# Start of a two-hop graph kernel: block 0 in halves, inputs regrouped, casts moved between engines and ahead of evictions

**Profiler page.** The page is one execution under the profiler, slowest core; times in us unless marked ns, Lnnn a source line. Parts: engine busy times, 40 slices in busy tenths (PEclk is TensorE's granted clock), DMA queues, the critical chain, the costliest instruction groups (busy, mean ns, idle before and its releaser), DMA issues.

```text
span 254.0 us, 2996 instructions
## 1 busy us (share of the span) xinstructions
PE 230.0 (91%) x1090; PEld 193.4 (76%) x1090; DVE 168.9 (66%) x331; ACT 62.5 (25%) x73; POOL 107.7 (42%) x115
## 2 busy tenths in 40 slices
PE   0599999968999999998599999999999999999943
PEld 0588888856888888887488888888888888867722
DVE  0389999984779032978449249779699275248663
ACT  2697786614002022000204130040040040020001
POOL 1121243589000016000702879889798747204240
PEclk9999999997999999999799999999999999999995
DMA  4988987885489412794081310412200100100040
GB/s 150 346 267 279 293 260 225 252 293 147 153 287 398 126 49 110 231 360 174 1 303 73 96 60 10 139 26 71 79 17 10 26 5 5 16 0 13 10 72 3
DMA packets 16406, 34.51 MB, mean 136 GB/s; under 512 B 4084, under 2 KB 10386, under 8 KB 16396
## 3 DMA queue, kind: packets, MB, share of 16 engines
q1 hardware_dynamic: 14620, 31.86, 37.3%
q0 software_dynamic: 1776, 2.53, 5.1%
HBM read 33.68 MB, written 0.71 MB: 135 GB/s over the span
## 4 chain that ended last, share of the span: by engine, by line
PE 48%; DVE 21%; DMA 20%; issue 5%; SPq 2%; ACT 1%; POOL 1%; DVEq 0%
PE ps L331 47%; DMA a_ring<-in_adj 16%; DVE picked L511 6%; DVE b_lo L447 4%; DMA row_vec<-vec_dram 3%; DVE b_hi L447 2%; DVE b_scale L398 1%; DVE at_hi L409 1%; DMA vec_dram<-in_rows 1%; DVE q L417 1%; SPq L209 1%; POOL at_lo L694 1%; DVE b_hi L423 1%; ACT b_hi L265 1%; PE ps L379 1%
## 5 line engine op out<-in xcount | busy, mean ns | idle before, releaser
L331 PE MATMUL ps<-b_hi,at_hi 128*128 128x512 f32 (+4 forms) x396 | 105.7, 375 | 7.0 <-POOL at_lo L694 3.8
L331 PE MATMUL ps<-b_lo,at_hi 128*128 128x512 f32 (+3 forms) x330 | 90.7, 374 | 0.0
L331 PE MATMUL ps<-b_hi,at_lo 128*128 128x512 f32 (+3 forms) x330 | 90.3, 372 | 0.0
L331 PEld LDWEIGHTS ps<-b_hi,at_hi 128*128 128x128 f32 (+1 forms) x396 | 70.0, 189 | 21.1 <-issue 6.8
L331 PEld LDWEIGHTS ps<-b_hi,at_lo 128*128 128x128 f32 (+1 forms) x330 | 58.6, 189 | 10.8
L331 PEld LDWEIGHTS ps<-b_lo,at_hi 128*128 128x128 f32 (+1 forms) x330 | 58.6, 188 | 10.9
L707 POOL DMA_INDIRECT picked<-y_dram,top_at x44 | 47.2, 1072 | 30.3 <-DVE top_at L562 14.0
L511 DVE SCALAR_TENSOR_TENSOR picked<-a_ring,row_vec 128x1354 bf16<-128x1354 f32 (+1 forms) x22 | 34.5, 1570 | 24.6 <-DMA a_ring<-in_adj 11.6
L694 POOL TENSOR_TENSOR at_lo<-at_raw,at_hi 128x768 fp32r<-128x768 f32 x7 | 13.8, 1965 | 69.0 <-ACT at_hi L294 69.0
L288 ACT ACTIVATE q<-ps,d 128x1354 f32<-128x1354 f32 x10 | 13.9, 1393 | 115.0 <-PE ps L331 101.0
L625 DVE SCALAR_TENSOR_TENSOR h<-picked,coef,h 128x64 f32<-128x64 f32 (+1 forms) x44 | 13.0, 294 | 26.6 <-DMA picked<-y_dram,top_at 25.2
(11 more groups left out here) (84 smaller groups left out, 105.9 us busy)
## 6 DMA issues: line engine op xcount, KB each, us to landing
a_ring<-in_adj SPq DMA_DIRECT2D x27, 677.0 KB, 5.3
at_raw<-in_adj_t SPq DMA_DIRECT2D x7, 768.0 KB, 7.9
at_raw<-in_adj_t SPq DMA_DIRECT2D x24, 128.0 KB, 4.0
row_vec<-vec_dram SPq DMA_DIRECT2D x3, 677.0 KB, 3.8
a_ring<-in_adj_tail SPq DMA_DIRECT2D x2, 677.0 KB, 4.1
picked<-y_dram,top_at POOLq DMA_INDIRECT x44, 2.5
a_ring<-in_adj SPq DMA_DIRECT2D x1, 391.4 KB
q<-in_xw_t POOLq DMA_DIRECT2D x1, 354.5 KB, 7.7
```

Of the source, the lines that this page charges most:

```text
L331: mm = nc.tensor.matmul(ps[0:w, base + c:base + c + cw], left[:, b, k, 0:w], right[:, k, c:c + cw], start=(k == 0 and n == 0), stop=(k == ...
```

**Timings so far.**

| what | before |
|---|---|
| median of three runs (lowest to highest) | 256.06 us (253.44 to 256.58) |
| profiled execution: its own time, its span | 255.81 us, 254.0 us |
| mean granted clock of PE over the span | 0.972 |
| busy over the span: PE, DVE, ACT, POOL | 230.0, 168.9, 62.5, 107.7 us |
| busy from 20 to 50 us: PE, DVE, ACT, POOL | 30.0, 29.9, 22.5, 11.6 us |
| DMA rate, whole span and from 20 to 50 us | 135 GB/s, about 260 GB/s |
| chain that ended last, by engine | PE 48%, DVE 21%, DMA 20%, issue 5% |

**Task.**

```python
def laplacian(A):
    dinv = 1.0 / sqrt(sum(A, axis=-1))
    return A * dinv[:, None] * dinv[None, :]
t = sigmoid(theta)                        # two numbers
S = laplacian(A)
S = eye(N) + t[0] * S + t[1] * (S @ S)
S = laplacian(S)
S = S * (rank of each entry in its row < 4)    # keep the four largest of a row
y = (S @ x) @ W.T + b
out = layernorm(x + y)                    # over the 64 columns, eps 1e-5
```

**Modification.** Block 0 of A's rows is loaded in two halves. ACT sums the first half and DVE the second; ACT then scales the last 330 columns and the first 512, and DVE the 512 between them, and PE takes the three column chunks in that order. The transposed pair of block 0, the identity, theta and the mask come in one load (`first`); the other pairs come from an array in which each block's two tiles lie side by side (`pairs`). The products for y come after block 0 instead of before it, with x's transpose on partitions 0 to 63 for five tiles and 64 to 127 for six. The high parts of the pairs for tiles 0 and 1 are cast by ACT (block 0's by POOL) and no longer by DVE. Of the second pair only tile 2 is still loaded a block at a time, and POOL casts it; tile 3 is one whole load like the later tiles, issued ahead of the ring loads that follow, and ACT casts it. For every tile from 3 on, ACT's cast is put ahead of the eviction of the tile two before. PE does the products of the high parts for both tiles before it waits for the low ones, and does the last three blocks for tile 0 first and then for tile 1.

```diff
+        at_raw = at_flat[:, :].rearrange("p (b k i) -> p b k i", b=2, k=K)
+        pair_raw = at_flat[:, :].rearrange("p (k b i) -> p k b i", k=K, b=2)
+        picked = keep[:, 0:PICKED].rearrange("p (s j c) -> p s j c", s=GS, j=TOP)
+        first_pair = keep[:, PICKED - 256:PICKED].rearrange("p (b i) -> p b i", b=2)
+        ident = keep[:, PICKED:PICKED + 128]
+        th_sb = keep[:, PICKED + 128:PICKED + 130]
+        tail_mask = keep[:, PICKED + 130:PICKED + 132]
+        xt_sb = q[:, 0, 0:XW]
+        wt_sb = q[:, 0, XW:XW + C]
...
-        y_ps = ps[:, 2 * SET:2 * SET + T * C]
+        y_ps = [ps[:, 2 * SET:2 * SET + Y_SPLIT * C], ps[:, 2 * SET + BANK:2 * SET + BANK + (T - Y_SPLIT) * C]]
...
-            def load_pair(m, k):
-                if m:
-                    sp.wait_ge(pair_hi[0], k + 1)
-                    sp.wait_ge(pair_lo[0], lows(k))
-                sp.dma_start(at_raw[:, :, k, :], adj_t[m:m + 2, :, k, :].rearrange("b p i -> p b i")
-                             ).then_inc(pair_in[k], 16)
+            def load_pair(k):
+                sp.dma_start(at_flat[:, 256 * k:256 * k + 256], pairs[k]).then_inc(pair_in[k], 16)
+
+            def load_third(k):
+
+                if k:
+                    sp.wait_ge(pair_hi, k)
+                    sp.wait_ge(pair_lo, lows(k))
+                sp.dma_start(pair_raw[:, k, 0, :], adj_t[2, :, k, :]).then_inc(third_in[k], 16)
 
             def load_at(m):
-                sp.wait_ge(lo_tail, m - 3)
+                sp.wait_ge(lo_tail, max(m - 3, 1))
                 sp.dma_start(at_raw[:, m % 2, :, :], adj_t[m]).then_inc(at_in[m % 2], 16)
...
-            for k in range(K + RING):
+            sp.dma_start(a_ring[:, 0, 0:HALF], adj[0:128, 0:HALF]).then_inc(half_in[0], 16)
+            sp.dma_start(a_ring[:, 0, HALF:N], adj[0:128, HALF:N]).then_inc(half_in[1], 16)
+            sp.dma_start(keep[:, PICKED - 256:PICKED - 256 + FIRST], first).then_inc(first_in, 16)
+            for k in range(1, RING):
                 load_a(k)
-                if k == 0:
-                    sp.dma_start(th_sb, theta.partition_broadcast(128)).then_inc(th_in, 16)
+                load_pair(k)
+                if k == 2:
+                    sp.dma_start(q[:, 0, 0:XW + C], xw_t).then_inc(xw_in, 16)
+            sp.dma_start(tail_ones, tail_diags).then_inc(const_in, 16)
+            for k in range(RING, K + RING):
+                load_a(k)
                 if k < K:
-                    load_pair(0, k)
-                if k == 0:
-                    sp.dma_start(const_sb[:, :], consts).then_inc(const_in, 16)
-                if k >= RING:
-                    load_pair(2, k - RING)
+                    load_pair(k)
+                load_third(k - RING)
             spread(0)
+            load_at(3)
             for n in range(K + RING, K + T):
                 load_a(n)
...
             def row_sum(k):
-                act.wait_ge(a_in[k % RING], 16 * (k // RING + 1))
+                act.wait_ge(a_in[k % RING], 16 * loads_of(k))
 
                 nc.scalar.activation(b_hi[:, k, :], a_ring[:, k % RING, :], ACT.Copy,
                                      accum_out=rowsum[:, k:k + 1]).then_inc(rs_ready, 1)
 
-            act.wait_ge(th_in, 16)
+            def pair_high(k):
+                act.wait_ge(pair_in[k], 16)
+                nc.scalar.activation(at_hi[:, :, k, :], pair_raw[:, k, :, :], ACT.Copy).then_inc(pair_hi, 1)
+
+            act.wait_ge(half_in[0], 16)
+            nc.scalar.activation(b_hi[:, 0, 0:HALF], a_ring[:, 0, 0:HALF], ACT.Copy,
+                                 accum_out=half_sum[:, 0:1]).then_inc(half_ready, 1)
+            act.wait_ge(first_in, 16)
             nc.scalar.activation(t_gate[:, :], th_sb, ACT.Sigmoid).then_inc(gate_ready, 1)
-            row_sum(0)
-            for k in range(K):
-                if 0 < k < K - 1:
+            act.wait_ge(gate_ready, 1)
+            nc.scalar.activation(t0_diags[:, 0:128], ident, ACT.Copy, scale=t_gate[:, 0:1]).then_inc(t0_ready, 1)
+
+            act.wait_ge(scale_ready, 1)
+            act.wait_ge(half_ready, 1)
+            act.wait_ge(half_in[1], 16)
+            nc.scalar.activation(b_hi[:, 0, 2 * BANK:N], a_ring[:, 0, 2 * BANK:N], ACT.Copy,
+                                 scale=b_scale[:, 0:1]).then_inc(top_full, 1)
+            nc.scalar.activation(b_hi[:, 0, 0:BANK], a_ring[:, 0, 0:BANK], ACT.Copy,
+                                 scale=b_scale[:, 0:1]).then_inc(bh_full, 1)
+            row_sum(1)
+            pair_high(1)
+            for k in range(1, K):
+                if 1 < k < K - 1:
                     row_sum(k + 1)
                 act.wait_ge(scale_ready, k + 1)
-                act.wait_ge(rs_ready, k + 1)
+                act.wait_ge(rs_ready, k)
                 nc.scalar.activation(b_hi[:, k, :], a_ring[:, k % RING, :], ACT.Copy,
                                      scale=b_scale[:, k:k + 1]).then_inc(bh_full, 1)
-                if k == 0:
-                    row_sum(1)
+                if k + 1 < K:
+                    pair_high(k + 1)
+                if k == 1:
+                    row_sum(2)
...
             for m in range(T - 1):
                 b = m % 2
                 act.wait_ge(tile_done, m + 1)
+                if 3 <= m + 2 < T:
+                    act.wait_ge(at_in[b], 16 * ((m + 1) // 2))
+                    nc.scalar.activation(at_hi[:, b, 0:HEAD, :], at_raw[:, b, 0:HEAD, :], ACT.Copy).then_inc(hi_head, 1)
+                    nc.scalar.activation(at_hi[:, b, HEAD:K, :], at_raw[:, b, HEAD:K, :], ACT.Copy).then_inc(hi_tail, 1)
                 if m == 0:
                     act.wait_ge(newton, 4)
                 if m == 1:
@@ -289,10 +337,6 @@
                                      scale=d[:, m:m + 1]).then_inc(evacuated, 1)
                 if m == 3:
                     root(1)
-                if 4 <= m + 2 < T:
-                    act.wait_ge(at_in[b], 16 * (m // 2))
-                    nc.scalar.activation(at_hi[:, b, 0:HEAD, :], at_raw[:, b, 0:HEAD, :], ACT.Copy).then_inc(hi_head, 1)
-                    nc.scalar.activation(at_hi[:, b, HEAD:K, :], at_raw[:, b, HEAD:K, :], ACT.Copy).then_inc(hi_tail, 1)
...
-            pe.wait_ge(xw_in, 16)
-            for m in range(T):
-                mm = nc.tensor.matmul(y_ps[0:rows(m), m * C:(m + 1) * C], xt_sb[:, m * 128:m * 128 + rows(m)],
-                                      wt_sb, start=True, stop=True)
-            mm.then_inc(y_mm, 1)
+            def product(m, k, left, right, chunks=CHUNKS, start=False, stop=False):
+
+                for c, cw in chunks:
+                    mm = nc.tensor.matmul(ps[:, m * SET + c:m * SET + c + cw], left[:, m, k, :],
+                                          right[:, k, c:c + cw], start=start, stop=stop)
+                return mm
+
+            def low_products(m, k):
+
+                product(m, k, at_hi, b_lo)
+                return product(m, k, at_lo, b_hi)
+
+            def y_products():
+                pe.wait_ge(xw_in, 16)
+                for i in range(T - Y_SPLIT):
+                    for side in range(2):
+                        m = side * Y_SPLIT + i
+                        if side or m < Y_SPLIT:
+                            p = slice(side * C, side * C + C)
+                            mm = nc.tensor.matmul(y_ps[side][0:rows(m), i * C:i * C + C],
+                                                  xt_sb[p, i * 128:i * 128 + rows(m)], wt_sb[p, :],
+                                                  start=True, stop=True)
+                mm.then_inc(y_mm, 1)
+
+            pe.wait_ge(first_hi, 1)
+            for n, (ready, chunk) in enumerate([(top_full, CHUNKS[2]), (mid_full, CHUNKS[1]), (bh_ready, CHUNKS[0])]):
+                pe.wait_ge(ready, 1)
+                product(0, 0, at_hi, b_hi, [chunk], start=True)
+            product(1, 0, at_hi, b_hi, start=True)
+            pe.wait_ge(b_ready, 1)
+            pe.wait_ge(pair_lo, 1)
+            low_products(0, 0).then_inc(steps_done, 1)
+            low_products(1, 0)
+            y_products()
+            for k in range(1, KW - 1):
+                pe.wait_ge(pair_hi, k)
+                pe.wait_ge(bh_ready, k + 1)
+                for m in range(2):
+                    product(m, k, at_hi, b_hi)
+                pe.wait_ge(b_ready, k + 1)
+                pe.wait_ge(pair_lo, k + 1)
+                low_products(0, k).then_inc(steps_done, 1)
+                low_products(1, k)
+            for m in range(2):
+                for k in range(KW - 1, K):
+                    if m == 0:
+                        pe.wait_ge(pair_hi, k)
+                        pe.wait_ge(b_ready, k + 1)
+                        pe.wait_ge(pair_lo, lows(k))
+                    mm = product(m, k, at_hi, b_hi, stop=(k == K - 1))
+                    if k < KW:
+                        mm = low_products(m, k)
+                    if k == K - 1:
+                        mm.then_inc(tile_done, 1)
```

(185 more changed lines are left out.)

10 lines of the change are left out of this document (2 added, 8 removed).

**Estimate beforehand.** The prediction took the multiplying engine (PE), busy 91% of the span, as the bound. Its terms, 3.8 + 1.6 + 2.3 + 0.9 + 1.0 = 9.6 us, took 256.06 to 246.5 us, range 243 to 252.5.

**After the run.** New time over old: 0.959, so faster.

The changed kernel took 244.37 us (median of four runs, 242.46 to 245.20). The kernel before, run on the same chip, took 254.75 us (253.14 to 256.58). The ratio is 0.959, with a 95% interval of 0.953 to 0.965: faster by 10.4 us, or 4.1%.

The account below looks back on a forecast made before the run.

Parts of the forecast that it names:

- The 3.8 us wait goes, with 1.6 us of low clock behind it: Sixth row tile: casting ahead of eviction and second square root removes PE's 3.8 us wait and about 1.6 us low-clock loss.
- 2.3 and 0.9 us of waits and 1.0 us of low clock go at the end of the first phase: End of first phase: waits for last block's masked low parts and tile 0's eviction go, with low-clock loss; 4.2 us.
- the stretch of four microseconds from 60 us: End of first phase: PE runs 4 us at a clock of 0.74, counted as about 1.0 us lost.
- They go because VectorE gives the pair casts away and so ends ahead of TensorE: End of first phase: VectorE, full from 20 to 50 us, gives both kinds of pair cast away and should finish first.
- Tile 0 ends some microseconds before tile 1, so the 0.9 us wait for its eviction goes: End of first phase: tile 0 ends some microseconds before tile 1; PE's 0.9 us wait for its eviction goes.
- The start counts zero: Start: y products move behind block 0, its first product nears 8 us, but PE waits for low parts; zero gain.
- the 2 us allowed: Start: margin of 2 us to either side of the zero gain counted there.
- The dot products come forward by some 6 us: Dot products' chain: hangs on VectorE's end of phase one, some 6 us earlier, so it should come forward as well.
- the slack that the forecast gave it: Tile after the sixth: needs its ring buffer ranked; the dot products' chain should come forward enough for this.

**Why the prediction was right in its total and wrong in one reason.**

The forecast was 246.5 us from 256.06, a gain of 9.6 us in a range of 243 to 252.5. Measured were 244.37 us and a gain of 10.4 us.

**Main cause: the cast that stood behind a square root.** ScalarE's cast of the sixth row tile waited in the queue for the second square root, which waits for VectorE's two passes of dot products; so TensorE waited 3.8 us and then lost about 1.5 us more at the low clock. Moved ahead, on the kernel before and with nothing else, the cast brought 4.9 us (250.86 us, ratio 0.977). Put back behind, in the changed kernel, it cost 7.7 us (252.11 us; 6.1 us by the ratios), with a TensorE wait of 7.0 us. With only the square root moved behind the cast the wait went as well (251.09 us), which names the square root as its cause.

**Second cause: the rebuilt first phase**, 3.7 us by itself (252.11 us, ratio 0.983). By ratios the two parts alone give 2.3% and 1.7%, and together 4.1%; with intervals of about 0.9% each, that is a sum. By itself the first phase could not give all that it saved: TensorE came 6.7 us earlier to the sixth tile, and 3.1 us of that turned into a longer wait for the same square root.

Point by point:

- *The 3.8 us wait goes, with 1.6 us of low clock behind it.* Right. Over 123.8 to 143.8 us the granted clock is 1.00 where it was 0.92.
- *2.3 and 0.9 us of waits and 1.0 us of low clock go at the end of the first phase.* Right in what went. The low clock was under-sized: from the start of tile 2 at 58.75 us it cost about 1.5 us, and the stretch of four microseconds from 60 us that the forecast counted left its beginning out.
- *They go because VectorE gives the pair casts away and so ends ahead of TensorE.* For the 2.3 us wait this step failed. TensorE waited there for GpSimd's mask of the last block. With the pair casts of blocks 1 to 11 back on VectorE the kernel took 243.9 us and had no such wait; with all casts back it took 245.4 us, with a wait of 1.6 us; with all casts back and the old order of the last blocks, 244.5 us and no wait for the mask. In this last kernel the mask ends at 52.15 us, 4.1 us earlier than in the kernel before (56.26 us). The earlier start gives 2.7 us of that: VectorE has block 0's low part ready at 11.8 us instead of 14.5. The other 1.4 us come up in the last blocks and fit the fourth row tile's leaving the phase, which halves the width of the later casts and low parts; no run puts it back, so that part stays argued. With the start made late instead (246.3 us) and the casts left off VectorE, the mask ended at 51.68 us and the wait stayed away too. So there is more than one relief, and the prediction credited one with all of it.
- *Tile 0 ends some microseconds before tile 1, so the 0.9 us wait for its eviction goes.* Right: with the old order of the last blocks put back alone, a wait of 0.9 us returns. It is not seen in the time (243.4 us).
- *The start counts zero.* Slightly wrong, inside the 2 us allowed. TensorE begins block 1 0.8 us earlier: the first product starts at 8.10 us, as forecast near 8, it then waits 1.0 us for low parts, and the y products take 2.0 us instead of 4.8, which the sum left out. Small inputs landing early are worth some 1.9 us of the kernel's time: with their load put behind block 1's it took 246.3 us, and tile 2 began 1.6 us later.
- *The dot products come forward by some 6 us.* Wrong in size. The second square root runs at 119.33 us instead of 120.75, only 1.4 us earlier, though the first pass begins at 59.82 us instead of 65.02. What the forecast left out is that GpSimd's low parts now fall into both passes and slow the dot products, 3.8 us in all: those of the fourth tile into the first pass, those of the sixth, whose cast was moved ahead, into the second. With the cast put back behind, the second pass ran undisturbed and the square root came 3.6 us earlier; with the cast alone moved in the kernel before, it came 2.0 us later. The tile after the sixth did not have the slack that the forecast gave it: it waits 0.6 us for the eviction of tile 4, which waits for tile 0 to be ranked. That wait was in the profiled run of the changed kernel alone, not in those with the casts or the order undone. That the shortfall cost no more is luck.

**What to carry to other kernels.**

An in-order queue holds work that has nothing to do with what it waits for: look for a long idle stretch of an engine that is hardly busy (19.2 us before a 0.2 us instruction), and ask what stands behind it that a busy engine wants. Until such a wait is gone, time saved ahead of it is partly given back: 6.7 us saved were worth 3.7 us here. Ask as well what the freed work will then run beside: the cast moved ahead brought GpSimd's low parts into VectorE's second pass and made it longer. Where a rebuild relieves the same wait in several ways, undo each of them and all together before giving one the credit; here one of them, the tile taken out of the phase, was never undone.

**What the runs showed of the hardware.**

**VectorE and GpSimd slow each other.** A dot product of 1354 elements took 1.57 us in all 22 cases before. After, with GpSimd making low parts at the same time, some took up to twice as long. The timeline after, of VectorE and then of GpSimd:

```profile
61.50 1.57 DVE L592 SCALAR_TENSOR_TENSOR keep<-a_ring,row_vec 128x1354 bf16<-128x1354 f32 x1
...
63.19 3.02 DVE L592 SCALAR_TENSOR_TENSOR keep<-a_ring,row_vec 128x1354 bf16<-128x1354 f32 x1
...
66.32 2.47 DVE L592 SCALAR_TENSOR_TENSOR keep<-a_ring,row_vec 128x1354 bf16<-128x1354 f32 x1
```
```profile
62.64 2.14 POOL L796 TENSOR_TENSOR at_lo<-at_raw,at_hi 128x768 fp32r<-128x768 f32 x1 [6.49 <-ACT at_hi L326]
64.74 2.62 POOL L799 TENSOR_TENSOR at_lo<-at_raw,at_hi 128x512 fp32r<-128x512 f32 x1
```

The same two GpSimd instructions took 1.84 and 1.29 us at 91 to 94 us, where no dot product ran. Over both passes VectorE was busy 38.3 us with the dot products instead of 34.5. Before the change tile 3's parts were finished by 63.8 us, ahead of the first dot product at 65.02; as one whole load they come on top of it. The second pass is slowed as well (1.94 and 2.46 us at 97 and 99 us), by the low parts of the tile whose cast was moved ahead. The Trainium skill, page "GPSIMD Engine Reference", section "Key points", says that GpSimd shares its SBUF interfaces with VectorE and contends with VectorE instructions that have two SBUF inputs; both operations here have two, and the trace agrees.

**Products of 64 rows that alternate between two halves of the array ran faster.** The 22 y products took 4.78 us one after another, and 2.00 us alternating between partitions 0 to 63 and 64 to 127 (1.47 us in five other runs). Not all of that is the two halves. At the start of the kernel products run at about half pace: three products of block 0 follow each other every 1.13 us, later ones every 0.62 us, though the granted clock over 9.0 to 13.6 us reads 1.00, so the rows do not say what slows them. The 4.78 us fell wholly into that slow stretch; in the run with the old order of the last blocks the 1.47 us fell wholly behind it. An estimate from these rows: 4.71 us from start to next start, scaled by 0.62 over 1.13, is 2.6 us, against 1.39 us alternating, so about 1.9 times for the halves. The Trainium skill, page "TensorEngine Tiling (Array Packing)", section "Theoretical Speedup", gives up to 2 times where one dimension is at most 64; the estimate agrees.

**Short waits of TensorE did not always cost clock.** After 0.6 us at 134 us, and after 0.9 us before tile 2 with the old order of the last blocks, the granted clock stayed at 1.00. It stayed there too after 1.6 us before block Y with all casts on VectorE. After 3.8 us it fell, to 0.91 over 114 to 134 us. With the cast alone moved, waits of 2.7 and 0.9 us were followed by 0.80 over 59 to 74 us; with the square root alone moved, waits of 2.0 and 0.9 us at the same place by 1.00. That difference is nearly 3 us, and times of one kernel spread like it: with the cast alone moved, the four runs took 248.65 and 250.32 us at mean granted clocks of 0.989 and 0.983, and 251.40 and 251.59 us at 0.971. What decides between the two, these runs do not show.
